# Local attention on one core: unmasked scores on 32-row tiles for two windows and four heads at a time, values projected by head parity

**Profiler page.** The page is one execution under the profiler, slowest core; times in us unless marked ns, Lnnn a source line. Parts: engine busy times, 40 slices in busy tenths (PEclk is TensorE's granted clock), DMA queues, the critical chain, the costliest instruction groups (busy, mean ns, idle before and its releaser), DMA issues. The chain is left out here.

```text
span 3504.2 us, 90505 instructions
## 1 busy us (share of the span) xinstructions
PE 3369.6 (96%) x33728; PEld 2122.8 (61%) x33728; DVE 2313.9 (66%) x2983; ACT 1771.5 (51%) x3078; POOL 2148.6 (61%) x2377
## 2 busy tenths in 40 slices
PE   7999999999999899999999999789998988999999
PEld 4566666666666466666666666556766986444444
DVE  6788888888885678788888887467775444222221
ACT  6555555555555755555555555456564431333332
POOL 6899999999999589999999999823233000000000
PEclk9999999999999999999999999899998999999999
DMA  2000000000000100000000000131121671101010
GB/s 72 2 13 6 6 12 6 6 12 6 6 13 11 40 2 13 6 7 10 6 12 6 6 12 7 36 88 62 62 64 43 180 223 34 36 24 36 24 36 18
DMA packets 62645, 110.85 MB, mean 32 GB/s; under 512 B 5568, under 2 KB 32832, under 8 KB 62528
## 3 DMA queue, kind: packets, MB, share of 16 engines
q1 hardware_dynamic: 57056, 100.19, 9.4%
q10 hardware_dynamic: 5472, 9.13, 0.7%
HBM read 75.74 MB, written 25.17 MB: 29 GB/s over the span
## 5 line engine op out<-in xcount | busy, mean ns | idle before, releaser
L433 POOL TENSOR_TENSOR p_low<-probs 128x384 bf16<-128x384 f32 x2048 | 1872.5, 937 | 190.4 <-ACT probs L343 104.8
L343 ACT ACTIVATE probs<-sT 128x512 f32<-128x512 f32 x2048 | 1112.5, 595 | 898.8 <-PE sT L200 898.0
L490 DVE TENSOR_REDUCE chunk_max<-s_max 128x1 f32<-128x1024 f32 x960 | 1175.0, 1224 | 386.5 <-PE s_max L190 380.8
L213 PE MATMUL acc<-g_sb,probs 128*128 128x129 bf16 x8192 | 861.9, 221 | 5.1 <-POOL p_low L433 4.4
L215 PE MATMUL acc<-g_sb,p_low 128*128 128x65 bf16 x8192 | 832.5, 193 | 0.0
L213 PEld LDWEIGHTS acc<-g_sb,probs 128*128 128x128 bf16 x8192 | 738.9, 98 | 131.9 <-POOL p_low L433 13.3
L215 PEld LDWEIGHTS acc<-g_sb,p_low 128*128 128x128 bf16 x8192 | 728.8, 98 | 120.3 <-issue 0.4
L199 PE MATMUL sT<-q,kh 128*128 (+1 forms) x2048 | 779.0, 380 | 0.0
L200 PE MATMUL sT<-q,kl 128*128 (+1 forms) x2048 | 777.5, 380 | 0.0
L190 PE MATMUL s_max<-kh,q 128*128 128x512 bf16 x1920 | 574.6, 381 | 6.8 <-DVE chunk_max L490 6.7
L496 DVE TENSOR_TENSOR p_low<-probs 128x256 bf16<-128x256 f32 x1024 | 514.0, 502 | 61.9 <-ACT probs L343 61.7
(11 more groups left out here) (109 smaller groups left out, 2972.8 us busy)
## 6 DMA issues: line engine op xcount, KB each, us to landing
band<-in_taps SPq DMA_DIRECT2D x128, 225.0 KB
x_ring<-in_x SPq DMA_DIRECT2D x16, 512.0 KB, 3.6
x_res<-in_x SPq DMA_DIRECT2D x32, 256.0 KB, 2.8
x_scratch<-y SPq DMA_DIRECT2D x32, 256.0 KB, 2.2
window_x_in<-x_scratch SPq DMA_DIRECT2D x16, 512.0 KB, 3.9
v_sb<-window_vt SPq DMA_DIRECT2D x128, 64.0 KB
o_scratch<-window_o_sb ACTq DMA_DIRECT2D x16, 512.0 KB, 2.8
osum<-o_scratch SPq DMA_DIRECT2D x4, 2048.0 KB, 16.0
```

What stands on the lines that cost most here:

```text
L213: nc.tensor.matmul(out, p_high[:, u % 4, cols], g_sb[:, 2 * u + k, :], start=u == 0 and k == 0 and t % 2 == 0, stop=False, skip_group_chec ...
L343: nc.scalar.activation(probs[:, u % 4, k * GROUP:(k + 1) * GROUP], sT[:, SCORE_BANK[j]], ACT.Exp).then_inc(exped, 1)
L433: last = nc.gpsimd.tensor_tensor(p_low[:, u % 4, cols], probs[:, u % 4, cols], p_high[:, u % 4, cols], ALU.subtract)
L490: nc.vector.tensor_reduce(chunk_max[:, p:p + 1], s_max[:].rearrange("p h n -> p (h n)"), X, ALU.max).then_inc(pair_free, 1)
```

**Timings so far.**

| | us |
|---|---|
| median of 3 runs (lowest, highest) | 3507.11 (3502.98, 3509.76) |
| the profiled execution | 3506.11 |
| its span, first to last instruction | 3504.2 |
| 15 steps with attention (first score of step 1 to first score of `last_chunk`) | 376.97 |

**Computes.**

```python
xn = _ln(xf, norm1_g, norm1_b)                     # per pixel, over 256 channels
qkv = (xw @ qkv_w.T + qkv_b).reshape(-1, N, 3, NH, hd).transpose(2, 0, 3, 1, 4)   # N = 64 pixels of a window
q, k, v = (qkv[0] * SCALE, qkv[1], qkv[2])
attn = jnp.einsum('whnd,whmd->whnm', q, k)         # w: 128 windows, h: 8 heads, d: 32
attn = jax.nn.softmax(attn + bias[None], axis=-1)
out = jnp.einsum('whnm,whmd->whnd', attn, v)
```

**Modification.**

- The queries lie in `q_sb` as they come from the projection, without zeros: one instruction on ACT and one on DVE in place of four each. The memset of `qm` goes.
- `scores` does all four pairs in one go: 64 matmuls, each with 32 rows (one head) by 64 columns (one window's queries) and 64 key pixels. Row group r holds heads r and r + 4, and each row group writes a bank of its own, `sc[:, r]`. The two windows of a pair fill the two halves of the partitions.
- `tp` are now the banks `sc[:, 2]` and `sc[:, 3]`. So `scores` waits for the previous tile's bias additions and copies of turned probabilities, and `turn(n, 0)` for all four bias additions of its tile.
- With the heads now along the columns, a transposition gives heads of even number in the upper and odd number in the lower 64 partitions. `project_values` therefore puts even heads into the upper and odd heads into the lower half: 32 matmuls of 128 rows by 64 columns with 128 columns moving, in place of 8 of 128 by 128 with 256 moving. Weights, biases and convolution taps are permuted on the host to match.
- SP stores the values of a tile with 16 DMAs of 32 KB in place of 8 of 64 KB. `outputs` is two instructions of 128x512 in place of four of 128x256.
- The orders in `step` change on PE, DVE, ACT and POOL. On PE the four projections of queries and keys stand together, and turns and weighings between the values' halves.

```diff
-        qm = sb("qm", [P, KT, 2, W // WS, 2, WS * WS])
+        q_sb = sb("q_sb", [P, KT, CHUNK])
-        vt = sb("vt", [P, 2, 4, C])
+        vt = sb("vt", [P, 2, W // WS, P])
-        sc = [bank("sc0"), bank("sc1")]
-        tp = [bank("tp0"), bank("tp1")]
+        sc = ctx.enter_context(nc.psum_tensor("window_sc", [P, 4, 512], F32))
+        tp = [sc[:, 2], sc[:, 3]]
...
                 for c in range(W // WS):
-                    sp.dma_start(v_sb[64 * b + i:64 * b + 64:WS, c::WS], vt[64 * (c % 2):64 * (c % 2) + 64, n % 2, c // 2]
-                                 ).then_inc(v_stored[n % 2], 16)
+                    for par in range(2):
+                        sp.dma_start(v_sb[64 * b + i:64 * b + 64:WS, c::WS, P * par:P * (par + 1)],
+                                     vt[64 * par:64 * par + 64, n % 2, c]).then_inc(v_stored[n % 2], 16)
...
                 subtract(0)
+                subtract(1)
+                normalise(0)
+                subtract(2)
+                subtract(3)
                 for p in range(1, PAIRS):
-                    subtract(p)
-                    normalise(p - 1)
-                normalise(PAIRS - 1)
+                    normalise(p)
...
             def project_values(k, h):
-                for p in range(2):
-                    t = (2 * h + p) * P
+                for c in range(4):
+                    t = (4 * h + c) * WS * WS
                     for kt in range(KT):
-                        last = nc.tensor.matmul(pj[h][:, p * C:(p + 1) * C], xn[:, k, kt, t:t + P],
-                                                qkvw_sb[:, kt, 2 * C:3 * C], start=kt == 0, stop=kt == KT - 1)
+                        for par in range(2):
+                            col = 2 * C + P * par
+                            last = nc.tensor.matmul(pj[h][64 * par:64 * par + 64, c * P:(c + 1) * P],
+                                                    xn[:, k, kt, t:t + WS * WS], qkvw_sb[:, kt, col:col + P],
+                                                    start=kt == 0, stop=kt == KT - 1)
...
-            def scores(n, p):
-                pe.wait_ge(att_biased, n * PAIRS + p + 1)
-                for w in range(2):
-                    t = p * P + w * WS * WS
-                    for hp in range(HP):
-                        lhsT = qm[:, hp // 2, hp % 2, 2 * p + w].rearrange("p b t -> p (b t)")
-                        last = nc.tensor.matmul(sc[p % 2][:, (2 * hp + w) * 64:(2 * hp + w + 1) * 64], lhsT,
-                                                k_sb[:, hp // 2, t:t + WS * WS], start=True, stop=True)
+            def scores(n):
+                for ct in range(KT):
+                    pe.wait_ge(q_ready[ct], n + 1)
+                    pe.wait_ge(k_ready[ct], n + 1)
+                pe.wait_ge(att_biased, n * PAIRS + 2)
+                pe.wait_ge(attT_ready, n * PAIRS + 2)
+                for p in range(PAIRS):
+                    for kt in range(KT):
+                        for w in range(2):
+                            t = p * P + w * WS * WS
+                            col = (p * KT + kt) * WS * WS
+                            for r in range(4):
+                                rows = slice(32 * r, 32 * r + 32)
+                                last = nc.tensor.matmul(sc[64 * w:64 * w + 64, r, col:col + WS * WS],
+                                                        q_sb[rows, kt, t:t + WS * WS], k_sb[rows, kt, t:t + WS * WS],
+                                                        start=True, stop=True)
                 last.then_inc(att_scored, 1)
...
             def queries(n):
                 dve.wait_ge(projected, n * SLOTS + 2)
-                for r in range(4):
-                    rows = slice(32 * r, 32 * r + 32)
-                    last = nc.vector.tensor_scalar(qm_head(rows, 1, r), pj[0][rows, :].rearrange(
-                        "p (c t) -> p c t", c=WS), SCALE, qb4[rows, 1:2], ALU.mult, ALU.add)
-                last.then_inc(q_ready[1], 1)
+                nc.vector.tensor_scalar(q_sb[:, 1], pj[0][:], SCALE, qb4[:, 1:2], ALU.mult, ALU.add).then_inc(q_ready[1], 1)
```

More of the change, by code:

```diff
@@ L830, in weigh @@
                 for w in range(2):
[L831 to L837, removed]
+                    for par in range(2):
+                        half = slice(64 * par, 64 * par + 64)
+                        for hp in range(HP):
+                            at = hp * P + 64 * w
+                            last = nc.tensor.matmul(ob[par][32 * hp:32 * hp + 32, (2 * p + w) * 64:(2 * p + w + 1) * 64],
+                                                    vt[half, k, 2 * p + w, HD * hp:HD * hp + HD],
+                                                    attT[half, p % 2, at:at + 64], start=True, stop=True)
                 last.then_inc(attended, 1)
@@ L844, in step @@
                 if attend:
[L845 to L849, removed]
+                    scores(n)
                 if normalise:
@@ L875, in step @@
                 if attend:
+                    turn(n, 1)
                     weigh(n, 1 - k, 0)
+                pe.wait_ge(k_ready[1], m + 1)
+                project_values(k, 0)
+                if attend:
+                    turn(n, 2)
                     weigh(n, 1 - k, 1)
-                    turn(n, 2)
-                pe.wait_ge(q_ready[1], m + 1)
-                project(k, pj[0], C)
+                if normalise:
+                    pe.wait_ge(std_done, m + 2)
+                project_values(k, 1)
                 if attend:
                     turn(n, 3)
[L883 to L886, removed]
                     weigh(n, 1 - k, 2)
                     weigh(n, 1 - k, 3)
-                for h in range(2):
-                    pe.wait_ge(k_ready[h], m + 1)
-                    project_values(k, h)
             def last_chunk(n):
[L894 to L898, removed]
+                scores(n)
                 pe.wait_ge(vt_ready, 2 * n + 4)
@@ L962, in outputs @@
                 act.wait_ge(o_stored[k], 16 * j + 1)
-                for w in range(2):
-                    for kt in range(KT):
-                        src = ob[w][:].rearrange("p (q k r s) -> p k q r s", k=KT, r=WS, s=WS)[:, kt]
-                        dst = o_sb[:, k, kt].rearrange("p (r q w s) -> p w q r s", r=WS, s=WS, w=2)[:, w]
-                        last = nc.scalar.activation(dst, src, ACT.Identity, bias=v("gaze_b", kt))
+                for kt in range(KT):
+                    last = nc.scalar.activation(
+                        o_sb[:, k, kt].rearrange("p (r c s) -> p c r s", r=WS, s=WS),
+                        ob[kt][:].rearrange("p (c r s) -> p c r s", r=WS, s=WS), ACT.Identity, bias=v("gaze_b", kt))
                 last.then_inc(o_copied, 1)
@@ L978, in step @@
                     exponent(n, 0)
+                queries(m)
+                if attend:
                     exponent(n, 1)
@@ L983, in step @@
                     exponent(n, 2)
-                queries(m)
+                keys(m)
                 if attend:
@@ L991, in step @@
                 if attend:
-                    copy_turned(n, 2)
-                keys(m)
-                if attend:
-                    copy_turned(n, 3)
+                    for p in range(1, PAIRS):
+                        copy_turned(n, p)
                     outputs(n, j, k)
@@ L1011, in _ @@
                 exponent(TILES - 1, p)
-                if p >= 2:
-                    copy_turned(TILES - 1, p - 2)
-            copy_turned(TILES - 1, 2)
-            copy_turned(TILES - 1, 3)
+            for p in range(PAIRS):
+                copy_turned(TILES - 1, p)
             outputs(TILES - 1, TILES // 2 - 1, 1)
```

97 lines of the change are left out of this document (44 added, 53 removed).

**Outcome.** The kernel now needs 1.7% less time.

| | us |
|---|---|
| median before, 4 runs (lowest, highest) | 3505.05 (3497.41, 3509.76) |
| median after, 4 runs | 3444.44 (3439.56, 3449.06) |
| ratio, 95% interval | 0.9827 (0.9811 to 0.9843) |
| profiled execution after, its span | 3439.56, 3437.8 |

The kernel is 1.7% faster, 1.6 us from the forecast of 3446. That the end fits does not mean that every term did, so the profile after is read term by term. First busy times by stretch, as in the earlier trace rows: one step (this stretch reaches 0.55 us into the next), the 15 steps, and the tail from the first score of `last_chunk` to its last output DMA.

The account below looks back on a forecast made before the run. PE was taken to bound the step: 20.05 us of work plus waits of 0.9 and 0.4, taken as 21.5 against 25.28. Fifteen steps save 57, head and tail 2 and 0.5, from 3506.1: forecast 3446, own range 3432 to 3456.

Parts of the forecast that it names:

- a PE wait that is none of the two: Sign against the prediction: PE waiting in a step other than for centering (0.9 us) or the last copy (0.4 us).
- What bounds the kernel: In the attention steps PE is full, 25.02 of 25.28 us, so whatever leaves PE shortens the step until another wait shows.
- Scores: PE's 128 score records per step at 13.7 ns each, four at a time: 1.76 us, where they took 7.04.
- Values and changes of shape: On PE per step: values 3.6 us with two column groups overlapping, and nine tile-shape changes of 0.09, 0.8 us.
- The two waits: PE waits per step: 0.9 us for centering before the second query projection, 0.4 for the last copy before the last weighing.
- Outputs: ACT's output instructions, two of 128x512 at 0.69 to 0.76 us against 1.57 for four: no gain.
- Head and tail: Outside the 15 steps: 2 us less before the first scores from shorter query copies, 0.5 less in the closing softmax chain.
- The sum: Window part: 15 steps x 3.8 = 57 us, plus 2 and 0.5 outside them, 59.5 off the profiled 3506.1.
- Stores: SP's 16 stores per step take 10.2 us; the next input load leaves 5.1 later, covered by some 13 us of slack.
- 1 and 2: Score tiles one after the other: step 26.8, about 3535 us, chance 0.07; only two at a time: 3474 us, chance 0.08.
- Rival 4: PE's clock falls in the steps' new waits to 0.9, work grows by 2.2 us per step: 3479 us, chance 0.05.
- Rival 3: Eight score tiles run at a time, centering wait shrinks by 0.7 us: 10 us less, 3436 us, chance 0.10.

**Why the prediction was right, and where it was not.**

The time came out as forecast, and so did the mechanism: PE bounds the step, the scores overlap, two short waits appear. By the prediction's own signs one thing speaks against it: "a PE wait that is none of the two" was to make it wrong, and such a wait, the loop's way back, is there. The 1.6 us are partly luck: the sum was taken off the profiled execution (3506.1 to 3446.6), and against the profiled execution after, 3439.56, it misses by 7.0.

- **What bounds the kernel**: held. PE at a granted clock of 1.00, and what left PE shortened the step (25.13 to 21.23; forecast 21.5).
- **Scores**: forecast 1.76 at 13.7 ns per record, measured 1.66 at 13.0. One tile at a time costs 51 ns, and 81 (10.37 / 128) in a set run mostly at half the clock; two column groups cost 26, four row groups 15, both together 13. Taking the price from weighing gave the right size; that 13.7 lies between the last two is luck, as weighing has tiles of another shape. The Trainium skill's two figures ("TensorE: Matmul & The Clock Gate", sections "Wait — 56ns, not 53.3ns?" and "Measured speedup vs the span model") would have made an estimated 3.2 and 2.3 us; with 1.66 us the trace agrees with neither.
- **Values and changes of shape**: forecast 3.6 and 9 x 0.09; measured 1.90 for each half with its change, as forecast together.
- **The two waits**: the last copy 0.40 as forecast (0.47 from start to start; moving the last turn got back 0.48). Centering released the second projection 6.09 after the first score, forecast 6.3. From start to start the wait for it was 0.88 in the step shown (2.60 behind a projection of 1.72), forecast 0.9; in brackets the profile counts 0.72, from the modelled end of the matmul before. In the steps without the pause the bracket shows 0.34 and start to start makes 0.60, because there `xn_ready` (the end of ACT's affine) comes 3.56 after the first score instead of 2.88, forecast 3.9, and the first projection starts 0.2 late, as forecast. ACT's rows for the two steps:

```profile
2393.27 1.26 ACT L962 ACTIVATE window_o_sb<-window_ob,window_vec_sb 128x512 f32<-128x512 f32 x2 [0.72 <-PE window_ob L846]
...
2395.13 1.52 ACT L935 ACTIVATE window_xn<-window_xh,window_vec_sb 128x512 f32<-128x512 f32 x2 [0.59 <-ACT window_o_sb L962]
...
2416.89 1.52 ACT L935 ACTIVATE window_xn<-window_xh,window_vec_sb 128x512 f32<-128x512 f32 x2 [0.59 <-ACT window_o_sb L962]
```

- **The loop's way back** was not in the sum: 0.55 in every second step, 4 us in all. Before, each step up to the last took 25.28, both of a round alike. It made up for terms that came out shorter (without it 21.06, not 21.5): PE's work in the step shown is 19.73 (21.08 less the waits of 0.88 and 0.47), not 20.05. So the 21.5 fits better than its parts.
- **Outputs** were forecast at 0.69 to 0.76 each, 1.38 to 1.52 for both, and took 1.26: 0.12 to 0.26 of the 0.34 by which `xn_ready` came earlier than forecast.
- **Head and tail**: the first step gained 1.4, forecast 2. The tail was forecast 0.5 shorter and became 0.35 longer; the step that failed is "gains the shorter scores but loses the early turns", whose second half was larger than its first. Before, the first turn came 7.36 us after the first score of the tail (2686.15):

```profile
2693.51 0.63 PE L821 MATMUL window_tp<-window_ident_sb,window_att 128*128 128x128 f32 x4
```

  Now it waits for the fourth bias addition, since it writes into the banks of the scores, and comes after 8.04:

```profile
2634.01 1.09 PE L832 MATMUL window_sc<-window_ident_sb,window_att 128*128 128x128 f32 x4 [6.18 <-DVE window_att L1055]
```

  That this wait alone makes the difference was not tried.
- **The sum** of window terms, 59.5, is what the profiled executions show, 59.5, but by luck: the head, the tail and the way back lost what the steps' shorter pieces gained.
- **The convolution** was missing. It gave 6 us more in the profiled execution, most of it for a reason that has nothing to do with its work: the program in front of it grew, and the stops fell on other matmuls. Padding moved 3 to 4.5 of the 6; that the stops are the loading of instructions was only argued. Between the spans the gain is 66.4, between the medians 60.6; the profiled execution is the fastest of its four, and what separates it from the median was not profiled, so that part stays open.
- **Stores**: SP's 16 stores take 10.35 us and the load leaves behind them; no wait of PE on a load appears in the steps:

```profile
2392.60 10.35 SPq L725 DMA_DIRECT2D v_sb<-window_vt  x16
2402.99 0.44 SPq L716 DMA_DIRECT2D window_x_in<-x_scratch  x1
```

- **Rivals**: 1 and 2 did not happen, but the experiments that forced them lost 123 and 34 us against the changed kernel, where the prediction's terms made 89 and 28. Both were priced too low; in both the granted clock fell, which their prices left out. In the first step on one tile, where it had hardly fallen in the scores (0.96), rival 1's 26.8 was near (26.41). Rival 4 had the clock fall in the waits; in the steps of the changed kernel it did not fall in waits of 0.4 to 0.9 us. Rival 3 did not happen.

**What to carry to other kernels.**

Small tiles pay only if consecutive matmuls go to different ones: with the same tiles, the order of issue made the difference between 60 us gained and 63 lost. When PE gets shorter, look for what it will wait for next and move that piece of order by itself: here one move won back part of a wait and uncovered a smaller one, a second won back all of another, and taking out the loop cost more than its pause. And a part of the program that the change doesn't touch can move by several us when the program ahead of it changes its length, so a gain of that size is to be read stretch by stretch before it is credited to the change.

**What the runs showed of the hardware that was not expected.**

- PE's granted clock fell to half, with PE busy all the time, in scores on one tile at a time (0.55 in 10.33 us), and behind scores on two tiles (0.53 in the mean after them, in the step shown); with four row groups in turn it stayed at 1.00 in the step.
- PE stopped for 0.5 to 3.1 us at places 126 to 128 matmuls apart in the early part of the convolution, and 122 to 134 instructions added ahead brought them forward by about half as many matmuls (61 to 67).
- PE idled 0.57 to 0.70 us in six of the seven rounds of a loop of two steps, and not there with the loop written out; behind a longer last piece (the kernel before, the mean at the end of the step) the same way back showed no idle time.
